# Constant row ahead of the row transposes, and x copied into y in DRAM with the output projection added by accumulating writes

### What does this kernel compute?

```python
def reference(L0_attn_x, L0_attn_w_qkv, L0_attn_w_out, L0_ffn_w1, L0_ffn_b1, L0_ffn_w2, L0_ffn_b2, L0_ffn_wr, L0_ffn_br):
    def _L0_attn_ref(x, w_qkv, w_out):
        ...
        scores = jnp.where(causal, scores, jnp.asarray(-1e+30, dtype=scores.dtype))
        attn = jax.nn.softmax(scores, axis=-1)
        out = jnp.einsum('bhqk,bhkd->bhqd', attn, v)
        out = out.transpose(0, 2, 1, 3).reshape(B, S, E)
        return jnp.einsum('bse,fe->bsf', out, w_out)

    def _L0_ffn_ref(x, w1, b1, w2, b2, wr, br):
        ...
        topk_vals, topk_idx = jax.lax.top_k(logits, K)
        gates = jax.nn.softmax(topk_vals, axis=-1)
        h = jax.nn.gelu(jnp.einsum('nd,edh->enh', xf, w1) + b1[:, None, :], approximate=False)
        y = jnp.einsum('enh,ehd->end', h, w2) + b2[:, None, :]
        c = jnp.einsum('eh,ehd->ed', jax.nn.gelu(b1, approximate=False), w2) + b2
        c_sum = c.sum(axis=0)
        yt = jnp.transpose(y, (1, 0, 2))
        y_sel = jnp.take_along_axis(yt, topk_idx[:, :, None], axis=1)
        c_sel = c[topk_idx]
        out = jnp.einsum('nk,nkd->nd', gates, y_sel - c_sel + c_sum[None, None, :])
        return out.reshape(Bx, Sx, Dx)

    x = L0_attn_x
    xn = _layernorm(x, axis=-1)
    x = x + _L0_attn_ref(xn, L0_attn_w_qkv, L0_attn_w_out) + _L0_ffn_ref(xn, ...)
    return x
```

### What was edited?

The x copy to y goes from SyncE's queue, DRAM to DRAM, one tile of 128 tokens every four early attention steps. VectorE copies the projection from PSUM into `xr` instead of adding, and GpSimd's queue adds `xr` to y by an accumulating write. The loads of the first second-layer weights (`pool_w2`) are issued between the twelfth and the thirteenth of these writes. The constant row's DMAs come ahead of the nine transposes. The exponential's scale is an immediate number instead of a column.

```diff
--- before.py
+++ after.py
@@ -343,7 +343,7 @@
     s_ln, s_rcp, s_cat = sem("log_sum"), sem("inv_sum"), sem("cat_made")
     s_dif, s_ex, s_msk2, s_lists = sem("gate_dif"), sem("gate_exp"), sem("mask2_made"), sem("list_operands")
     s_idx, s_hp, s_hps, s_hidx = sem("idx_made"), sem("half_made"), sem("half_shifted"), sem("half_idx_made")
-    s_xr, s_y0 = [sem(f"xr{b}") for b in range(4)], [sem(f"y0_{b}") for b in range(4)]
+    s_xy, s_y0 = sem("x_in_y"), [sem(f"y0_{b}") for b in range(4)]
     s_ga, s_xg, s_xz = [sem(f"gath{t}") for t in range(9)], sem("xg_made"), sem("xg_zeroed")
     s_w1, s_w2 = [sem(f"w1_{b}") for b in range(4)], [sem(f"w2_{b}") for b in range(4)]
     s_b2, s_cp, s_crow, s_cbc = sem("b2_row"), sem("cp_made"), sem("crow_stored"), sem("cbc_read")
@@ -387,12 +387,6 @@
         s.dma_start_transpose(
             bass.AP(xg, t * 128, [[8 * XS, 128], [XS, 8], [1, 128]]), buf[:]).then_inc(s_xg, 16)
 
-    def sp_load_xr(s, ts):
-        b = ts % 4
-        if ts >= 4:
-            s.wait_ge(s_y0[b], 16 * (ts // 4))
-        s.dma_start(xr[b][:], x_h.ap()[ts * 128:(ts + 1) * 128, :]).then_inc(s_xr[b], 16)
-
     def sp_b2(s, e_):
         s.dma_start(b2bc[:], bass.AP(b2_h, e_ * D, [[0, 128], [1, D]])).then_inc(s_b2, 16)
 
@@ -411,12 +405,13 @@
             for t in range(nr):
                 sp_rows(s, t, 5, xstB[t])
         for e_ in range(NE):
+            if f:
+                sp_crow(s, e_)
             if e_ < NE - 1:
                 s.wait_ge(s_h, H0[f] + (2 * e_ + 2) * 16 * st.n)
                 for t in range(nr):
                     sp_rows(s, t, (2 if f else 6) + e_, xstB[t])
             if f:
-                sp_crow(s, e_)
                 if e_ < NE - 1:
                     s.wait_ge(s_cful, e_ + 1)
                     sp_b2(s, e_ + 1)
@@ -440,21 +435,14 @@
             if ts >= 1:
                 s.wait_ge(s_xnst, 16 * ts)
             s.dma_start(xn_h.ap()[ts * 128:(ts + 1) * 128, :], xnb[ts % 4][:]).then_inc(s_xnst, 16)
+        for ts in range(NTS):
+            s.wait_ge(s_av, 4 * ts + 4)
+            s.dma_start(y_h.ap()[ts * 128:(ts + 1) * 128, :], x_h.ap()[ts * 128:(ts + 1) * 128, :]).then_inc(s_xy, 16)
         s.wait_ge(s_hp, 1)
         s.dma_start(hpf[64:128, :], hpf[0:64, :]).then_inc(s_hps, 16)
         s.dma_start(uidx[:], idx_sb[64:128, :]).then_inc(s_hps, 16)
         for t in range(9):
             sp_rows(s, t, 1, xstA[t % 6])
-        s.wait_ge(s_av, 7 * 40 + 4)
-        s.wait_ge(s_cat, 7 * 4 + 1)
-        s.wait_ge(s_gev, EV_DVE[PLACE[("q", 7, 3)]])
-        for ts in range(4):
-            sp_load_xr(s, ts)
-        for ts in range(NTS):
-            s.wait_ge(s_gev, EV_DVE[PLACE[("o", ts, 1)]])
-            s.dma_start(y_h.ap()[ts * 128:(ts + 1) * 128, :], xr[ts % 4][:]).then_inc(s_y0[ts % 4], 16)
-            if ts + 4 < NTS:
-                sp_load_xr(s, ts + 4)
         s.wait_ge(s_xg, 16 * 9)
         sp_b2(s, 0)
         sp_ffn(s, main)
@@ -627,10 +615,15 @@
                 g.wait_ge(s_g, PLACE[("q", 7, 3)] + 1)
                 for b in range(4):
                     pool_w1(g, 0, b)
-        g.wait_ge(s_cat, 32)
-        g.wait_ge(s_av, N_ST)
-        for b in range(4):
-            pool_w2(g, 0, b)
+        g.wait_ge(s_xy, 16 * NTS)
+        for ts in range(NTS):
+            if ts == 12:
+                g.wait_ge(s_cat, 32)
+                for b in range(4):
+                    pool_w2(g, 0, b)
+            g.wait_ge(s_gev, EV_DVE[PLACE[("o", ts, 1)]])
+            g.dma_start(y_h.ap()[ts * 128:(ts + 1) * 128, :], xr[ts % 4][:], accum_op=ALU.add
+                        ).then_inc(s_y0[ts % 4], 16)
         g.wait_ge(s_hidx, 1)
         pool_ffn(g, main)
         with g.If(g.value_load(nmxi[0:1, 0:1]) > CAP - 1):
@@ -846,7 +839,7 @@
             a.wait_ge(s_av, i - 2)
         src = SB[i % 2][:].rearrange("p (h c) -> p h c", h=2)[:, :, 0:n]
         dst = p_sb[i % 3][:].rearrange("p (h c) -> p h c", h=2)[:, :, 0:n]
-        a.activation(dst, src, AF.Exp, bias=cneg8[:, 0:1], scale=c0125[:, 0:1]).then_inc(s_exp)
+        a.activation(dst, src, AF.Exp, bias=cneg8[:, 0:1], scale=0.125).then_inc(s_exp)
 
     def act_ffn(a, st):
         f, n = st.half, st.n
@@ -1065,10 +1058,9 @@
             v.tensor_copy(v_sb[:, ts * D + half * 512:ts * D + (half + 1) * 512], bank).then_inc(s_gev)
         elif gr[0] == "o":
             ts, half = gr[1:]
-            if half == 0:
-                v.wait_ge(s_xr[ts % 4], 16 * (ts // 4 + 1))
-            v.tensor_tensor(xr[ts % 4][:, half * 512:(half + 1) * 512], bank,
-                            xr[ts % 4][:, half * 512:(half + 1) * 512], ALU.add).then_inc(s_gev)
+            if half == 0 and ts >= 4:
+                v.wait_ge(s_y0[ts % 4], 16 * (ts // 4))
+            v.tensor_copy(xr[ts % 4][:, half * 512:(half + 1) * 512], bank).then_inc(s_gev)
         elif gr[0] == "rank":
             v.tensor_copy(spf[:], FB[0][:, 0:64])
             v.tensor_copy(totf[:], FB[1][:, 0:64]).then_inc(s_gev)
```

### What did one profiled run look like?

How to read it: one execution, slowest core, us unless ns; L and a number is a source line. 1 busy time by engine, 2 the same in 40 slices (tenths; PEclk the granted TensorE clock), 3 DMA queues, 4 the chain that set the end, 5 groups by cost and what they waited for, 6 DMA issues and landing times.

```text
span 1662.1 us, 23363 instructions; the slowest of 8 cores (1647.8 to 1662.1 us)
## 1 busy us (share of the span) xinstructions
PE 1499.7 (90%) x8520; PEld 695.6 (42%) x8520; DVE 428.4 (26%) x797; ACT 633.2 (38%) x828; POOL 214.9 (13%) x218
## 2 busy tenths in 40 slices
PE   2679999789998895999988999989999979999995
PEld 1332222232222231654643654644654634654642
DVE  3356776832222221001014001013011023011032
ACT  2457777668888540420410420410410400411400
POOL 1000000000200000020006120006120006100033
PEclk9789999999999897999998999999999999999998
DMA  9330000003501969550979990979981979961448
GB/s 259 109 76 2 14 14 14 1 2 64 126 3 19 197 164 207 85 109 6 147 120 152 161 163 10 143 133 151 160 152 24 143 120 154 164 89 27 76 76 141
DMA packets 113154, 165.27 MB, mean 99 GB/s; under 512 B 42248, under 2 KB 75144, under 8 KB 112528
## 3 DMA queue, kind: packets, MB, share of 16 engines
q0 software_dynamic: 64176, 118.50, 46.0%
q1 hardware_dynamic: 48864, 45.20, 10.3%
HBM read 183.57 MB, written 46.15 MB: 138 GB/s over the span
## 4 chain that ended last, share of the span: by engine, by line
PE 77%; DMA 6%; ACT 4%; SPq 4%; DVE 4%; issue 3%; DVEq 1%; POOL 0%; ACTq 0%; POOLq 0%
PE P L779 28%; PE P L802 23%; PE P L697 10%; PE P L749 5%; PE P L727 5%; SPq L387 4%; PE P L753 3%; DMA y<-xr 3%; DMA xn_tm<-xnb 1%; ACT rcp L907 1%; ACT p L849 1%; DVE cat L1223 1%; PE P L798 1%; ACT rcp L905 1%; DMA xr<-x 1%
## 5 line engine op out<-in xcount | busy, mean ns | idle before, releaser
L862 ACT ACTIVATE h_sb<-P,b_sb 128x364 bf16<-128x364 f32 (+1 forms) x384 | 216.2, 563 | 702.4 <-PE P L779 702.4
L779 PE MATMUL P<-xg,w1b 128*128 128x364 bf16 (+1 forms) x3072 | 474.7, 317 | 2.6 <-DVE xg L1159 2.6
L802 PE MATMUL P<-w2b,h_sb 128*128 128x512 bf16 x2048 | 450.9, 383 | 28.3 <-DVE yacc L1145 28.3
L849 ACT ACTIVATE p<-P,cneg,c 128x1024 bf16<-128x1024 f32 (+1 forms) x320 | 336.5, 1074 | 113.7 <-PE P L727 104.6
L779 PEld LDWEIGHTS P<-xg,w1b 128*128 128x128 bf16 x3072 | 300.5, 98 | 176.6 <-issue 4.4
L802 PEld LDWEIGHTS P<-w2b,h_sb 128*128 128x128 bf16 x2048 | 201.2, 99 | 277.4 <-issue 42.6
L697 PE MATMUL P<-xn_fm,wp 128*128 128x512 bf16 x512 | 149.6, 390 | 4.7 <-DVE lst L1076 2.3
L749 PE MATMUL P<-p,v_sb 128*64 128x512 bf16 (+3 forms) x640 | 121.6, 375 | 25.9 <-DVE cat L1223 18.8
L727 PE MATMUL P<-q,k 64*128 64x512 bf16 (+3 forms) x640 | 116.3, 360 | 11.5 <-ACT p L849 11.0
L753 PE MATMUL P<-p,ones_bf 128*64 128x512 bf16 (+3 forms) x640 | 115.3, 353 | 0.0
L923 DVE SCALAR_TENSOR_TENSOR junk<-xt,mv,wr_bc 128x512 bf16<-128x512 f32 x128 | 93.7, 749 | 5.9 <-issue 0.5
(11 more groups left out here) (145 smaller groups left out, 648.7 us busy)
## 6 DMA issues: line engine op xcount, KB each, us to landing
w1b<-w POOLq DMA_DIRECT2D x32, 1024.0 KB, 19.9
w2b<-w POOLq DMA_DIRECT2D x32, 1024.0 KB, 23.1
xt<-x SPq DMA_DIRECT2D x8, 1024.0 KB, 26.1
xr<-x SPq DMA_DIRECT2D x16, 512.0 KB, 7.1
y<-xr SPq DMA_DIRECT2D x16, 512.0 KB, 6.6
wp<-wqk POOLq DMA_DIRECT2D x8, 512.0 KB, 6.3
xn_tm<-xnb SPq DMA_DIRECT2D x16, 256.0 KB, 2.1
wv<-wv POOLq DMA_DIRECT2D x2, 1024.0 KB, 14.9
```

The costliest lines, as they stand in the source:

```text
L779: m = t.matmul(bank[:, 0:st.chunks[k]], w1b[b][:, dc * 512 + (hc % 4) * 128:dc * 512 + (hc % 4 + 1) * 128], xg[:, dc * XS + st.at[k]:dc * ...
L802: m = t.matmul(pt[:, half * 512:(half + 1) * 512], h_sb[:, hc * CAP + tt * 128:hc * CAP + (tt + 1) * 128], w, start=(hc == 0), stop=(hc == ...
L849: a.activation(dst, src, AF.Exp, bias=cneg8[:, 0:1], scale=c0125[:, 0:1]).then_inc(s_exp)
L862: a.activation(h_sb[:, hc * CAP + st.at[k]:hc * CAP + st.at[k] + st.chunks[k]], PH[i % 4][:, 0:st.chunks[k]], AF.Gelu, bias=b1_sb[:, col:c ...
```

### How fast was the old version?

| what | value |
|---|---|
| time, median of 3 runs | 1663.87 us (1662.88 to 1694.17) |
| the profiled execution | 1663.92 us, span of its slowest core 1662.1 us |
| TensorE matmul busy | 1499.7 us, 90% of the span |
| ScalarE, VectorE, GpSimd busy | 38%, 26%, 13% |
| granted TensorE clock, slowest core | 0.964 of full |
| DMA, mean | 99 GB/s; software queue 46.0% of the 16 engines, hardware queue 10.3% |
| chain that ended last | TensorE 77%, DMA 6%, ScalarE 4%, SyncE's queue 4%, VectorE 4% |

### Did it help?

New time over old: 0.9844, so faster.

| | before | after |
|---|---|---|
| median of 4 runs beside each other | 1676.64 us | 1638.64 us |
| profiled execution, span of its slowest core | 1663.92 us, 1662.1 us | 1636.74 us, 1635.1 us |
| spans of the eight cores | 1647.8 to 1662.1 us | 1602.8 to 1635.1 us |

The ratio of the times is 0.9844, with a 95% interval of 0.9802 to 0.9885: about 26 us less. It leaves out disturbed runs, which the two medians contain. The cores, which lay within 14 us of each other, now lie 32 us apart.

The account below looks back on a forecast made before the run. TensorE was taken as the bound outside two standstills, in the expert stage and the output projection. Sum: 1664 - 28 (eviction waits) - 4 (slower matmuls) - 23 (projection) + 10 (partial stalls) = 1619 us, range 1597 to 1658.

Parts of the forecast that it names:

- the projection: Output projection: without the residual load, a buffer waits for one accumulating write only; 20 to 25 us back, 23 in the sum.
- 22 in the experts: Expert stage: 28 us of eviction waits and 4 us of slower matmuls gained, less 10 us for partial stalls.
- the eviction wait: Expert stage: constant row ahead of the transposes, read back by about 860, ends TensorE's three waits, 28.3 us.
- the price of the transposes: Expert stage: nine transposes beside scatters take about 40 us, just fitting before the next expert; 10 us off for partial stalls.
- the 4 us taken for the slower matmuls behind a wait: Expert stage: 160 matmuls ran at 0.23 us instead of 0.216; up to 8 us may return, 4 in the sum.
- The strongest rival: Expert stage: transposes starve behind scatters, 25 us per expert instead of 9.4, projection still held; about 1700 us; slower 0.09.
- The scale as a number: Attention's exponential: an immediate scale instead of a column changes nothing measurable.

### Why was the prediction right on the projection and wrong on the experts?

The main cause of the outcome: the output projection, from the last exponential to the first hidden phase, fell from 58.2 to 31.9 us, and this is the gain. The new place of the constant row gave the slowest core nothing, since the nine row transposes, the last of which are now issued while the scatters run, arrive late: a wait of 28.3 us for the eviction (VectorE empties a PSUM tile, for which it needs the constant row) became one of 34.3 us for the transposed rows. On the slowest core the prediction had 23 us to gain in the projection, 22 in the experts and nothing in attention; measured were 26.3 us gained, 5.9 us lost and 6.6 us gained, together 27.0 us of span. That the time nevertheless came as close as it did, 1638.6 us for a forecast of 1619, is in part luck: an attention gain that was not forecast stands in for a small share of the experts' gain that did not come. With the old order put back and the rest of the change kept, the time was 0.9818 of the kernel before (0.9762 to 0.9874), as good as the change with its 0.9844 (0.9802 to 0.9885); with the new order alone it was 1.0005 (0.9975 to 1.0034).

- **Right: the projection, forecast at 20 to 25 us back.** It gave 26.3 us (24.6 us in the mean of the cores), and the wait for a residual tile went from 21.2 to 1.1 us. It hangs on the place of the second weights, which the prediction named only as a small cost. With accumulating writes, but the weights issued ahead of tile 8's write instead of tile 12's, the wait was 25.3 us, one write stayed 34 us in the queue, and the time was 0.9975 (0.9944 to 1.0005). With the weights as late as in the change, but x still loaded into the buffers, the wait stayed at 19.2 us: the ring of load, add and store kept pace until the weights were issued, and then a store took 14.2 us instead of 5.3 and the last load 9.1 us. So the ring was slow beside 4 MB of weights and not by itself. That the accumulating write is needed is shown for this place of the weights only; weights issued behind the last load of x were not tried.
- **Right: the eviction wait ends with the constant row read back early.** It was 28.3 us and left no row on the slowest core.
- **Wrong: the price of the transposes.** The prediction gave them a third of the DMA engines, found that about 40 us just fit before the next expert, and took off 10 us. That term of the sum was mis-sized: the wait for the rows came to 34.3 us on the slowest core and 7.3 to 34.3 us on the eight, up to 23.2 us at a time. From the first issue to the last landing, nine transposes took 54.8, 62.3 and 58.5 us for the three experts, not 40, where the first time about 47 us were to be had, and the last transpose of the first round alone took 41.6 us. What the small packets get can be read from the queues in a stretch of 22 us (packets, MB, share of 16 engines). Before the change, the transposes beside one weight load:

```profile
q1 hardware_dynamic: 8801, 2.19, 57.6%
q0 software_dynamic: 1040, 1.05, 41.8%
```

  After the change, in the same stretch of time (843 to 865 us), the end of the transposes beside the scatters:

```profile
q1 hardware_dynamic: 1026, 0.25, 74.9%
q0 software_dynamic: 365, 1.32, 57.7%
```

  The packets themselves are not to be compared: the first stretch holds all nine transposes, the second hardly more than the last one, which was outstanding all the time (from 833.9 to 875.4). The time of a packet is: share times 16 engines times 22 us, over the packets, gives 0.023 us for one of the hardware queue before and 0.257 us after. The software queue's packets beside them were 1.0 KB before and 3.6 KB after, in the mean. So a share of the engines' time was the wrong measure: what it buys in packets depends on what runs on the other queue. The Trainium skill, "DMA: Bandwidth & Descriptors", section "Queues, rings and completion order", says that a DMA engine goes round the queues and changes over at packet boundaries. By that rule small packets can wait out the large ones of a neighbour, and the trace agrees in direction, with 0.257 us for a small packet instead of 0.023; the changing over itself no run here shows.

  The cause is shown by a run that changes the scatters alone: held back until the transposes had landed, they left a transpose at most 6.1 us from issue to landing instead of 43.0 us, TensorE waited 1.1 us for rows and never for the eviction, and the time was 0.9624 of the kernel before (0.9591 to 0.9658). The change had 36 us more in it.
- **Wrong: the 4 us taken for the slower matmuls behind a wait.** A wait remained, and so did its echo, which moved from the output phase to the hidden phase: the hidden phase behind the wait took 61.9 us and not 59.0. The granted clock of the kernel after, in the 43 us that hold the first of these waits (about 9 us of it idle), in the 10 us behind it and in the next 52 us (stretch; busy us of TensorE, its weight loads, VectorE, ScalarE and GpSimd; granted clock, DMA share, GB/s):

```profile
833.00:876.00 43.00, 34.21 (x156) 15.40 (x159) 9.15 (x9) 0.00 (x0) 16.51 (x11) 0.95 1.26 105
876.00:886.00 10.00, 9.99 (x48) 5.58 (x49) 4.61 (x4) 2.82 (x5) 6.05 (x5) 0.72 0.97 175
886.00:938.00 52.00, 52.00 (x340) 32.90 (x340) 0.00 (x0) 23.66 (x43) 6.25 (x8) 1.00 1.06 167
```

  Behind the pause TensorE ran part of 10 us at the lower of its two clocks (0.72 is a mean between 1.2 and 2.4 GHz), and then at the full one. In the run with the scatters held TensorE did not pause there, and its granted clock is 1.00 from 810 to 870 us.
- **The strongest rival was the right mechanism at half its size.** The prediction named the starving transposes, at 25 us an expert, as the way to a slower kernel. They cost about 11 us an expert on the slowest core, close to the 9.4 us that they replaced, and the projection paid as forecast; so the kernel ended faster.
- **The scale as a number** was forecast to change nothing measurable. The time alone, 0.9983 (0.9954 to 1.0012), does not resolve it. But the full-size exponential fell from 1202 to 1111 ns. The Trainium skill, "ScalarE: Activation LUTs", in its section "What ACT_TABLE_LOAD costs", gives about 93 ns for each column operand; the trace agrees with 91 ns. Most of this became idle time: attention ended 5.6 us earlier in the mean of the cores with the whole change, and 2 to 3 us earlier with the number alone. The rest probably comes from the loads of x that no longer stand in the last pair of heads; no run shows it.

### What carries over to other kernels?

When one wait is removed by moving work later in a queue, look at what will run beside that work in its new place, and price it there, by the time that its packets take beside the neighbour's and not as a share of busy DMA time. Where a transfer with a deadline and small packets runs beside bulk traffic that nobody waits for, try holding the bulk traffic back; here one wait did it. In a ring of buffers, look at what sits ahead of the releasing write in its queue and beside the ring's own transfers: 4 MB of weights ahead of the write that a later tile needed took away the whole gain, and ahead of the last four writes, which no later tile needed, they cost nothing that shows. Where the slowest of several cores sets the time, a wait that is uneven between them costs more than its mean: the wait for the rows was 23.7 us in the mean of the cores and 34.3 us on the slowest.

### What did the runs show of the hardware?

Nine transposes took 14.1 us to issue and at most 6.1 us each to land when the accumulating scatters were held, and 32.9 us to issue and up to 43.0 us each to land beside them (issue in the first round, landing in all, on the slowest core of each run). A DMA engine's busy share does not tell these apart: in the stretch where the transposes starved, the two queues' packets together took 132.6% of the engines' time, so the packets' times overlap and a share of them is no measure of the work done. An accumulating write of 512 KB from SBUF to y landed in 6.5 us in the median of the changed kernel, and in 34 us behind four weight loads of 1 MB in the same queue. A 128x1024 exponential took 1202 ns with scale and bias as columns and 1111 ns with the scale as a number.
